# Second attention of a Flamingo block: projection of six row tiles moved into the attention's tail, w3 loaded during it, other heads turned by TensorE

**Trace summary.** One profiled execution on the slowest core, in us unless ns is written; L12 is line 12 of the kernel. 1 busy time (PEld: TensorE's weight loads), 2 busy tenths in 40 slices (PEclk: granted clock), 3 DMA queues, 4 the chain that ended last, 5 costly groups with the idle time before them and its releaser, 6 DMA issues.

```text
span 864.6 us, 13986 instructions
## 1 busy us (share of the span) xinstructions
PE 771.1 (89%) x4776; PEld 443.1 (51%) x4776; DVE 571.9 (66%) x1238; ACT 383.5 (44%) x660; POOL 373.1 (43%) x398
## 2 busy tenths in 40 slices
PE   7999999999999877788787789889999999999883
PEld 4647776544347332333323445445557976677531
DVE  4958876269754899999989497886541125215955
ACT  3344442321101798988989054556211344340211
POOL 3413403134232277877877270300161026892335
PEclk9999999999999999999989999999999999999997
DMA  9500000201520789999888300350663142892013
GB/s 290 115 1 1 1 1 30 62 1 35 104 57 1 123 154 172 171 168 159 163 160 158 71 1 1 116 143 2 183 164 130 49 133 73 191 297 64 13 13 37
DMA packets 217243, 82.28 MB, mean 95 GB/s; under 512 B 179506, under 2 KB 214990, under 8 KB 217182
## 3 DMA queue, kind: packets, MB, share of 16 engines
q1 hardware_dynamic: 214238, 76.23, 40.6%
q0 software_dynamic: 2944, 5.25, 2.6%
HBM read 33.21 MB, written 8.40 MB: 48 GB/s over the span
## 4 chain that ended last, share of the span: by engine, by line
PE 57%; DVE 12%; DMA 9%; issue 8%; POOL 7%; ACT 5%; ACTq 0%; DVEq 0%; POOLq 0%; SPq 0%
PE psum L479 6%; DMA hT<-hT 4%; PE psum L655 4%; PE psum L1724 3%; PE psum L635 3%; POOL hT L1234 3%; PE psum L518 3%; PE psum L1393 2%; PE psum L483 2%; DVE cx L2352 2%; PE psum L459 2%; ACT arena L1205 2%; PE psum L1128 2%; POOL moe_in L1855 2%; PE psum L2002 2%
## 5 line engine op out<-in xcount | busy, mean ns | idle before, releaser
L1287 DVE TENSOR_SCALAR_CACHE_REDUCE psum<-psum,arena 128x1024 f32<-128x1024 f32 x128 | 159.0, 1286 | 13.7 <-PE psum L1128 12.7
L336 POOL TENSOR_TENSOR rstd<-ve,neg_half 128x1 f32<-128x1 f32 x64 | 39.5, 621 | 181.7 <-DVE ve L326 181.2
L1128 PE MATMUL psum<-arena 128*128 128x512 bf16 x256 | 80.7, 398 | 38.8 <-ACT arena L1205 24.9
L1234 POOL TENSOR_SCALAR hT<-arena 128x1024 f16<-128x1024 f32 x86 | 90.0, 1047 | 43.8 <-ACT arena L1205 31.3
L1205 ACT ACTIVATE arena<-psum,am 128x1024 f32<-128x1024 f32 x86 | 95.8, 1117 | 14.2 <-DVE psum L1287 12.0
L713 POOL TENSOR_TENSOR arena<-arena,mask 128x1024 f32<-128x1024 f32 x16 | 30.0, 1899 | 56.0 <-PE psum L635 56.0
L1128 PEld LDWEIGHTS psum<-arena 128*128 (+1 forms) x256 | 15.4, 98 | 73.6 <-issue 33.0
L1205 ACT ACTIVATE sg<-psum,am 128x1024 f32<-128x1024 f32 x42 | 46.9, 1117 | 5.5 <-DVE psum L1287 4.4
L1234 POOL TENSOR_SCALAR hT<-sg 128x1024 f16<-128x1024 f32 x42 | 44.0, 1047 | 12.4 <-ACT sg L1205 8.4
L1116 PE MATMUL psum<-hT,arena 128*32 128x256 f16 x352 | 43.7, 287 | 3.0 <-DMA hT<-hT 3.0
L479 PE MATMUL psum<-xT,arena 128*128 128x512 f32 (+1 forms) x96 | 45.3, 593 | 0.0
(11 more groups left out here) (409 smaller groups left out, 1775.0 us busy)
## 6 DMA issues: line engine op xcount, KB each, us to landing
hT<-in_L_ffn_expert_masks SPq DMA_DIRECT2D x32, 256.0 KB, 4.1
arena<-in_L_ffn_w_gate SPq DMA_DIRECT2D x2, 1408.0 KB
arena<-in_L_ffn_w_up SPq DMA_DIRECT2D x2, 1408.0 KB
arena<-in_L_ffn_w_down SPq DMA_DIRECT2D x2, 1408.0 KB
moe_in<-xT SPq DMA_DIRECT2D x2, 1024.0 KB, 6.9
hT<-moe_in SPq DMA_DIRECT2D x4, 512.0 KB, 5.6
moe_out<-arena SPq DMA_DIRECT2D x16, 128.0 KB, 1.7
weights<-in_L_ffn_w SPq DMA_DIRECT2D x2, 640.0 KB, 5.7
```

The costliest lines, as they stand in the source:

```text
L336: pool.tensor_tensor(rstd[:, t:t + 1], ve[:, t:t + 1], neg_half[:, t:t + 1], ALU.pow).then_inc(sig("ln_rstd"), 1)
L1128: mm = pe.matmul(psum[:, score_banks(c), :][:, g, :], QT[:, bass.ds(row_tile(j, c), 1), pair, :].rearrange("p t q -> p (t q)"), KT[c % 2][ ...
L1234: pool.tensor_scalar(Y1[:, n % Y_SLOTS, :], pe1(n), 255.0, 1024.0, ALU.mult, ALU.add)\
L1287: dve.tensor_scalar(s, s, size1[:, bass.ds(n, 1)], None, ALU.mult, ALU.min, accum_out=am[:, bass.ds(n, 1)])\
```

**Starting point.**

| | before |
|---|---|
| median of 3 runs | 867.15 us |
| the three runs | 865.44, 867.15, 875.17 us |
| the profiled execution | 866.36 us, span 864.6 us, granted clock 0.975 |
| PE busy | 771.1 us (89%) |
| DVE busy | 571.9 us (66%) |
| ACT busy | 383.5 us (44%) |
| POOL busy | 373.1 us (43%) |
| the core's L1287 on DVE | 128 instructions, mean 1286 ns, the first near 290 us, the last at 473.67 us |

**Task.**

```python
def _L1_xattn_ref(x, cond, Wq, bq, Wkv, bkv, Wp, bp):      # 16 heads of 16, 1024 queries, 1024 keys
    q = (x @ Wq + bq).reshape(1, B * N, H, hd)
    kv = (cond @ Wkv + bkv).reshape(1, -1, 2, H, hd)
    ...
    q = _fq_sym(q, axis=-1)                                 # fake int8
    k = _fq_sym(k, axis=-1)
    v = _fq_sym(v, axis=2)
    attn = jnp.einsum('bhqd,bhkd->bhqk', q, k)
    attn = jax.nn.softmax(attn.astype(jnp.float32), axis=-1)
    attn = _fq_unsigned(attn, axis=-1)                      # fake uint8, scale by the row's maximum
    out = jnp.einsum('bhqk,bhkd->bhqd', attn, v)
    ...
    return out @ Wp + bp

def _L1_ffn_ref(x, w1, w2, w3):                             # F1 = 704
    def _quantize(w):
        gamma = jnp.mean(jnp.abs(w))
        return jnp.clip(jnp.round(w / (gamma + EPS)), -1.0, 1.0)
    ...
    hidden = jax.nn.sigmoid(_bitlinear(x, w1)) * _bitlinear(x, w2)
    return _bitlinear(hidden, w3)

x = x + jnp.tanh(g_xattn[1]) * _L1_xattn_ref(_layernorm(x, axis=-1), ctx_2048, ...)
x = x + jnp.tanh(g_ffn[1]) * _L1_ffn_ref(_layernorm(x, axis=-1), L1_ffn_w1, L1_ffn_w2, L1_ffn_w3)
```

**Change tried.**

- A third ring of PSUM banks, 4, 5, 0, 1, 2, 3, is used for the projection of this attention and its additions to X. Tiles 0 and 1 are projected at step 128 of the core, tiles 2 and 3 at step 130, tiles 4 and 5 at step 137, when the last value products are issued, and tiles 6 and 7 behind them.
- VectorE leaves the core before the last row tile's outputs are read; it reads them between the fourth and the fifth addition to X, and adds their two parts itself, which GpSimd did.
- w3 is loaded in four pieces during the core, one at each of the first four heads past the 32nd that TensorE turns.
- TensorE turns heads 4 and 12 of each 16; before, heads 5 and 13.

```diff
--- before.py
+++ after.py
@@ -145,6 +145,7 @@
         psum = ctx.enter_context(nc.psum_tensor("psum", [P, 8, 512], F32))[...]
         ring_a = Ring([psum[:, i, :] for i in range(4)], sig("act_bank_full"), sig("act_bank_evacuated"))
         ring_v = Ring([psum[:, i, :] for i in range(4, 8)], sig("dve_bank_full"), sig("dve_bank_evacuated"))
+        ring_p = Ring([psum[:, i, :] for i in (4, 5, 0, 1, 2, 3)], sig("token_bank_full"), sig("token_bank_evacuated"))
         ids = {}
         x_done = {}
 
@@ -454,18 +455,21 @@
         def project_pe(pe, w, bias):
 
             for t in range(NB):
-                bank = ring_v.claim(pe)
-                for c in range(DC):
-                    pe.matmul(bank[:, 0:D], xT[:, c, t * P:(t + 1) * P], w[:, c, :], start=(c == 0), stop=False)
-                ring_v.fill(add_bias_pe(pe, bank, bias))
-
-        def add_to_x(dve, l, scaled_gate=None):
+                project_tile_pe(pe, w, bias, t, ring_v)
+
+        def project_tile_pe(pe, w, bias, t, ring):
+            bank = ring.claim(pe)
+            for c in range(DC):
+                pe.matmul(bank[:, 0:D], xT[:, c, t * P:(t + 1) * P], w[:, c, :], start=(c == 0), stop=False)
+            ring.fill(add_bias_pe(pe, bank, bias))
+
+        def add_to_x(dve, l, scaled_gate=None, ring=ring_v):
 
             def add(t):
-                bank = ring_v.take(dve)
+                bank = ring.take(dve)
                 r = dve.scalar_tensor_tensor(X[:, t, :], bank[:, 0:D], gate(l) if scaled_gate is None else scaled_gate,
                                              X[:, t, :], ALU.mult, ALU.add)
-                x_done[t] = x_done[t, l] = (ring_v.evacuated, ring_v.release(r))
+                x_done[t] = x_done[t, l] = (ring.evacuated, ring.release(r))
                 return x_done[t]
             return add
 
@@ -901,8 +905,9 @@
         NS = NB * H
         SCORE_PAIRS, BODY = 3, 3 * H
         OUT_BANK, TURN_BANK = 6, 7
-        GROUP, TURN_EVERY, TURN_AT, LAG_TURN, LAG_V = 4, 8, 5, 5, 8
+        GROUP, TURN_EVERY, TURN_AT, LAG_TURN, LAG_V = 4, 8, 4, 5, 8
         LAG_INVERT, LAG_REPEAT, LAG_SPREAD, LAG_OUT, LAG_ADD = 3, 2, 7, LAG_V + 2, LAG_V + 1
+        PROJECT_AT = {NS: (0, 1), NS + 2: (2, 3), NS + LAG_V + 1: (4, 5)}
         LATE_PAIR = NB // 2 - 1
         LATE_AT = {"round": 3, "repeat": 8, "turn": 20}
 
@@ -1163,11 +1168,18 @@
                         mm = pe.matmul(psum[:, TURN_BANK, chunk * P:(chunk + 1) * P], inv_wide[:, chunk * P:(chunk + 1) * P],
                                        identf, start=True, stop=True)
                     mm.then_inc(sig("sums1_spread"), 1)
-
-            core(pe, step, LAG_V + 1)
-            pe.wait_ge(sig("p1_ready"), NS)
-            pe.wait_ge(sig("o1_ready"), NB)
-            project_pe(pe, W1p, "L1_xattn_bp")
+                for t in PROJECT_AT.get(c0, ()):
+                    project_early(t)
+
+            def project_early(t):
+                pe.wait_ge(sig("o1_ready"), t + 1)
+                if t < 6:
+                    pe.wait_ge(sig("p1_ready"), NS - 2 + t // 2)
+                project_tile_pe(pe, W1p, "L1_xattn_bp", t, ring_p)
+
+            core(pe, step, LAG_V + 2)
+            for t in range(PROJECT_AT[NS + LAG_V + 1][-1] + 1, NB):
+                project_early(t)
 
         def xa1_act(act):
             def repeat(p):
@@ -1238,7 +1250,6 @@
                     if t >= 0 and h == H - 1:
                         work(t)
             repeat_inverse(NB - 1)
-            add_parts(NB - 1)
 
         def xa1_dve(dve, step):
             def quantise_queries(p):
@@ -1267,19 +1278,32 @@
             late = quantise_steps(LATE_PAIR)
             dve.wait_ge(sig("sv_ready"), 2)
 
+            def read_outputs(j, c):
+                t = row_tile(j, c)
+                wait_values(dve, j, c)
+                wait_step(dve, "scale1_ready", t)
+                wait_step(dve, "o1_ready", t + -1)
+                for i in range(2):
+                    for chunk in range(DC):
+                        at = (2 * chunk + i) * P
+                        read = dve.scalar_tensor_tensor(out_parts[:, i, chunk, :], psum[:, OUT_BANK, at:at + P], sv_of[:, chunk, i:i + 1],
+                                                        scale1[:, chunk, :], ALU.mult, ALU.mult)
+                read.then_inc(sig("o1_read"), 1)
+
+            def last_outputs(t):
+
+                if t == 1:
+                    wait_values(dve, 0, NS - 2 * GROUP - 1)
+                elif t == 3:
+                    read_outputs(0, NS - 1)
+                    dve.wait_ge(sig("o1_read"), NB)
+                    dve.tensor_tensor(xT[:, :, (NB - 1) * P:], out_parts[:, 0, :, :], out_parts[:, 1, :, :], ALU.add)\
+                       .then_inc(sig("o1_ready"), 1)
+
             def core_step(j, c0):
                 m, c = trails(j, c0, LAG_OUT)
                 if m is not None and c % H == H - 1:
-                    t = row_tile(j, c)
-                    wait_values(dve, j, c)
-                    wait_step(dve, "scale1_ready", t)
-                    wait_step(dve, "o1_ready", t + -1)
-                    for i in range(2):
-                        for chunk in range(DC):
-                            at = (2 * chunk + i) * P
-                            read = dve.scalar_tensor_tensor(out_parts[:, i, chunk, :], psum[:, OUT_BANK, at:at + P], sv_of[:, chunk, i:i + 1],
-                                                            scale1[:, chunk, :], ALU.mult, ALU.mult)
-                    read.then_inc(sig("o1_read"), 1)
+                    read_outputs(j, c)
                 n, c = trails(j, c0, 0)
                 if n is not None:
                     wait_step(dve, "s1_full", n)
@@ -1293,17 +1317,25 @@
                     wait_step(dve, "p1_ready", m)
                     wait_step(dve, "o1_ready", row_tile(j, c) + -1)
                     dve.reciprocal(inv, qs[:, bass.ds(row_tile(j, c) * H, H)]).then_inc(sig("sums1_inverted"), 1)
-            core(dve, core_step, LAG_OUT)
-            dve.wait_ge(sig("w3_loaded"), 16)
+            core(dve, core_step, LAG_INVERT)
+            dve.wait_ge(sig("w3_loaded"), 16 * 2 * DC)
             dve.tensor_reduce(gam[:, 2:3], w3n, AX.XY, ALU.add, apply_absolute_value=True).then_inc(sig("w_sums"), 1)
-            norm_dve(dve, 3, add_to_x(dve, 2))
+            norm_dve(dve, 3, add_to_x(dve, 2, ring=ring_p), last_outputs)
+
+        W3_AT = dict(zip([n for n in range(2 * H, NS) if by_tensor(n)],
+                         [(c, slice(i * F1 // 2, (i + 1) * F1 // 2)) for c in range(DC) for i in range(2)]))
 
         def turns1(sp):
 
             for n in range(NS):
+                if n == 2 * H:
+                    sp.wait_ge(*q1_turned(NB - 1))
                 if n == LATE_AT["turn"]:
                     turn_queries1(sp, 2 * LATE_PAIR, NB)
                 if by_tensor(n):
+                    if n in W3_AT:
+                        c, part = W3_AT[n]
+                        load(sp, w3n[:, c, part], A["L1_ffn_w3"][c * P:(c + 1) * P, part], "w3_loaded")
                     continue
                 wait_step(sp, "y1_ready", n)
                 if n >= PT_SLOTS:
@@ -1365,6 +1397,7 @@
 
         def ff1_pe(pe):
             pe.wait_ge(sig("ternary"), 4)
+            pe.wait_ge(ring_p.evacuated, 6)
             for w in (w1n, w2n):
                 for c in range(DC):
                     bank = ring_a.claim(pe)
@@ -1378,6 +1411,7 @@
                         mm = pe.transpose(bank[:, at:at + fn], w[0:fn, f0 // P, c * P:(c + 1) * P], identf[0:fn, 0:fn])
                 ids["w12T"] = ring_a.fill(mm)
             tokens_T_pe(pe, xn, sig("ln_ready"), lambda t: 3 * NB + t + 1, (0, 0, 0, 3))
+            pe.wait_ge(ring_p.evacuated, NB)
             ids["xT", "ff1", 0], ids["xT", "ff1", 1] = ids["xT", 0], ids["xT", 1]
             magnitudes_pe(pe, 2, 3)
             pe.wait_ge(ring_a.evacuated, ids["w12T"])
@@ -1484,8 +1518,6 @@
             turn_keys1(sp)
             turn_queries1(sp, 0, 2 * LATE_PAIR)
             turns1(sp)
-            sp.wait_ge(sig("v1_done"), 2 * NS // GROUP)
-            load(sp, w3n, A["L1_ffn_w3"].rearrange("(c p) n -> p c n", p=P), "w3_loaded")
 
 
         STEPS2 = NB * 2
```

**Effect.** Run time went down by 1.1%.

| | before | after |
|---|---|---|
| median | 866.3 us (4 runs) | 856.5 us (854.6 to 857.93, 4 runs) |
| ratio to before | | 0.9886, 95% interval 0.984 to 0.9932 |
| the profiled execution | 866.36 us, span 864.6 us | 857.93 us, span 856.2 us |
| granted clock, mean | 0.975 | 0.972 |
| PE, DVE, ACT, POOL busy | 771.1, 571.9, 383.5, 373.1 us | 774.1, 570.3, 385.3, 372.5 us |

The kernel after is 9.8 us faster by the medians; the two traces differ by 8.4 us. The timeline has marks that both kernels share: the reciprocals of the row tiles' sums (L1295, now L1319) and the inverse deviations of the norms (L336, now L337). They cut the two spans into stretches.

What follows compares the result with a forecast made beforehand. VectorE was taken to bound the core (18.71 of 20 us busy), a serial chain the second attention's end. Terms: -9 + 1.5 + 1 = -6.5 us, giving 860.5 us, range 857 to 865.

Steps and rivals of the forecast that it cites:

- The tail: End of the second attention: 9 us less from last outputs' read to last addition; last products start about 1.5 us later.
- The w3 load in the core: Four pieces, 4.81 us of transfer, meet nearly full DMA engines in the core; counted as 1 us more.
- The turned heads: In the core, the shifted turn of heads 4 and 12 by itself was claimed to be worth nothing.
- everything behind the last addition follows unchanged: Behind the second attention: the feed-forward follows the last addition in either kernel, so the gain should reach the end.

**Why the prediction was right in its tail and wrong in its core.**

The prediction was 860.5 us, range 857 to 865, most likely within 1%, a gain of 6.5 us; the kernel took 856.5 us, 9.8 us less than before. The direction was right and the size too small. That the two gains lie this close is luck: a miss of 7.9 us in the core and one of 6.6 us in the last attention have opposite signs and nearly cancel.

**The main cause.** The tail behind the second attention's core got 8.4 us shorter, since its additions no longer wait for a load and for eight projections in a row, and the core 6.9 us shorter, since VectorE's and ScalarE's work outside the steady step now overlaps. The last attention, which the change doesn't touch, got 6.6 us longer because TensorE's clock fell there. These three come to 8.7 us less and the other stretches to 0.3 us more, which gives the 8.4 us between the two traces; the medians, 9.8 us apart with an interval of some 4 us to either side, agree.

**The tail: right.** The forecast was 9 us less from the read of the last outputs to the last addition and 1.5 us more ahead of it. Measured were 14.35 - 5.27 = 9.1 us less, and 0.7 us more (6.83 us from the last reciprocal to that read before, 7.56 after), half of what was allowed: 8.4 us together. What the forecast did not say is that the parts don't add up. With the w3 load alone moved into the core the tail stayed at 22.1 us against 22.2, as eight projections then held the additions up; with the load moved, VectorE's order changed as well and all projections behind the last products it was 21.3 us; with early projections too it was 13.8 us. Two waits of like length lay side by side, and removing the load uncovered the projections. Early projections with the load left in place were not run; that they would gain nothing is argued from the load alone, which held up the first addition.

**The w3 load in the core: right that it is small.** 1 us was allowed for four pieces in a full DMA queue. With the load alone moved the core took 158.3 us, against 157.9 and 158.3 us in two traces of the kernel before, so the cost is within 0.4 us.

**The turned heads: wrong, and this is the step that failed.** The prediction held that turning heads 4 and 12 instead of 5 and 13 "by itself is worth nothing", beside the reading that VectorE, busy 18.71 of 20 us, bounds the core; in the same window ScalarE was busy 18.53 us. That one change alone cut the core from 157.9 to 150.5 us. VectorE is not the bound by itself: VectorE, ScalarE and TensorE pass each head on through three pairs of PSUM banks, and the first two both need 1.2 us for it. Once in a row tile VectorE leaves this circle for 1.12 us to read the outputs, and twice ScalarE leaves it for 1.01 us to copy a turned head. Before, ScalarE first sat idle for 1.03 us behind VectorE's detour and took its own one step later, so the circle paid for both. After, VectorE's detour and one of ScalarE's two overlap. With heads 5 and 13 kept and only their turn made one step earlier, the core took 152.1 us and ScalarE's waits for VectorE fell from 12.5 to 3.0 us: it is mostly the step that counts, not the head. The busy shares could not show it, but the trace of before did, in a wait of ScalarE of 1.03 us behind each of the seven reads in the core.

**A second step that failed: 6.6 us given back.** The prediction took it that everything behind the last addition follows unchanged and the gain reaches the end. The next 238 us did, within 0.3 us. In the last attention the output matmuls ran at half clock for 13.7 us. The same 16 output matmuls, before:

```profile
781.53 1.88 PE L2002 MATMUL psum<-arena 128*128 128x34 f32 x16
```

and after:

```profile
767.43 3.48 PE L2034 MATMUL psum<-arena 128*128 128x34 f32 x16
```

With more unread matmuls beside them in both kernels, the clock stayed at full speed there. The medians of four executions were then 869.3 and 853.1 us, 16.1 us apart, with a spread of 7 and 6 us. In their traces core and tail together are 14.2 us shorter after the change, and the last attention took 66.2 us before it and 63.2 after. These last 3 us go with the clock too: it fell for 6.8 us early in that attention in the trace of the kernel before, and not in the other.

**What stays open.** Whether the change causes this fall. The stretch took 70 us in two of two traces of the kernel after, and 63.2 and 63.5 us in two of the kernel before. But it also took 70 us with the turned heads alone, with the turn one step earlier alone, and with the w3 load alone moved, where core and tail are as long as before; and 63 us with all of the change but the turned heads, and with all but the early projections. So no part of the change is shown to bring it by what it does to its own stretch. It may hang on where in time the last attention comes to lie, or on the execution. The traces bear on both. In all five with the long fall, a shorter one of 6.8 us had begun 2.5 to 3.0 us behind the start of the stretch, and the long one began 41 us after it. In the four others with the unread matmuls unchanged, the first fall in the stretch began 2.0 to 2.1 us behind its start, or 5.5 us, and no long one came. And of the ten executions with the turn one step earlier alone, four took 858 to 860 us where the traced one took 867.6; their mean granted clock was 0.975 to 0.981 against 0.968, and 13.7 us at half clock make 0.008 of such a span. So the fall may well come and go between executions of one kernel, as the moment of the first one shifts by a microsecond. That is not shown: none of the short executions was traced, nor one of the longest of the kernel before, which was timed between 860.3 and 876.5 us.

**What to carry to other kernels.**

In a circle of engines that are equally full, look at the steps in which each engine leaves it for other work. Here two detours of about 1 us in neighbouring steps cost twice, in the same step once; a wait that repeats once per tile in the trace is the sign, and a shift by one step is the test. When a load and a row of matmuls both stand between the same two events, removing one can give nothing (0.1 us here for the load): sum the chain that remains before counting the one that goes. And when a gain is smaller at the end than where it was made, compare the stretches that were not touched, clock first.

**What the runs showed of the hardware that was not expected.**

The clock fell while TensorE was never idle. From 730 to 785 us its records cover 54.31 of 55 us in the kernel after, and yet the granted clock of 764 to 778 us is 0.59: from 766.4 us on it is at the lower of its two levels (1.2 and 2.4 GHz). What ran in these 14 us, up to 777 us, were matmuls of 128x34 float32, with four unread ones of 128x240 float16 for each row tile; ahead of them there were also matmuls of 64x512 float32. A busy share of 100% in the records is thus no sign of full clock. The Trainium skill ("TensorE: Matmul & The Clock Gate", What's actually happening) has it that a block sets the clock by how busy TensorE has been recently, and that its gate has only the two levels. The trace agrees with the levels (1.88 and 3.48 us for the same 16 matmuls); the busy share that the records show does not foretell this fall.

VectorE's normalisation of a tile, 0.40 us for most tiles, was held up to the end of a GpSimd memset in both kernels. The timeline after:

```profile
483.96 0.40 DVE L331 TENSOR_SCALAR xn<-X,mv,rstd 128x256 f32<-128x256 f32 x1
...
484.81 4.18 DVE L331 TENSOR_SCALAR xn<-X,mv,rstd 128x256 f32<-128x256 f32 x2 [0.16 <-POOL rstd L337]
...
485.34 3.51 POOL L1596 MEMSET arena<- 128x4096 f32 x1
```

Two of them take 4.18 us, and the second ends 0.14 us behind the memset of 3.51 us. The Trainium skill ("SBUF — State Buffer", SBUF: two separate sides) says that a GpSimd instruction and a VectorE instruction of certain kinds, such as one in a mode that uses two ports, lock a shared port pair for the whole instruction, and that the other engine is blocked. The trace fits that in when the wait ends; in which mode the normalisation ran stands in no row. That wait stands in the chain ahead of the feed-forward before and after the change alike, and was not tried.
